# LoRA block kernel on eight cores: gathers held back in GpSimd's queue, and the identity added into two diagonal squares of w0 by GpSimd

## The chip, the cores and the metric

The kernel runs on all 8 cores of one Trainium2 chip. Each core takes 8 of the 64 sequences and all of the weights. The time is the device time of the slowest core in microseconds (us); several executions are taken and their median is given.

## What is computed

Two residual stages, each with a low-rank (LoRA) part whose matrices are picked for each sequence by an index:

```python
def _L0_cond_ref(x, adapter_ids, base_weight, base_bias, lora_A_w, lora_B_w):
    result = jnp.einsum('bsd,od->bso', x, base_weight) + base_bias
    h = jnp.einsum('bsd,brd->bsr', x, lora_A_w[adapter_ids])
    return result + jnp.einsum('bsr,bor->bso', h, lora_B_w[adapter_ids])
...
    def lora_add(base, inp, A, B):
        t = jnp.einsum('bri,bni->bnr', A[layer_idx][lora_indices], inp)
        return base + jnp.einsum('bor,bnr->bno', B[layer_idx][lora_indices], t) * SCALE
    gate = lora_add(jnp.einsum('bnh,fh->bnf', x, W_gate), x, A_gate, B_gate)
    up = lora_add(jnp.einsum('bnh,fh->bnf', x, W_up), x, A_up, B_up)
    act = jax.nn.silu(gate) * up
    down = lora_add(jnp.einsum('bnf,hf->bnh', act, W_down), act, A_down, B_down)
...
x = x + _L0_cond_ref(x, itok_B_6_15, ...)
x = x + _L1_cond_ref(x, ..., itok_B_2_6, 0)
```

x is 64 x 32 x 512, so a core has 256 tokens of 512 features. The hidden width is 1376, padded to 11 blocks of 128. The rank is 16, so the low-rank rows of a core's 8 sequences fill 128 partitions.

## The kernel before

It is written with one instruction list for each engine and semaphores between them. Features lie on partitions and tokens along the free dimension, so that x is four tiles of 128 x 256. Each product of TensorE is exact enough for float32 by splitting both factors: `hi` is the value cast to the reduced type float32r (ScalarE), `lo` is the rest (VectorE subtracts, helper `rest`, L384), and three products lo*hi, hi*lo, hi*hi are summed (`mm3`, L549). So each weight tile passes DMA, then ScalarE, then VectorE, then TensorE.

**First layer.** w0 is four tiles of 128 x 512 (the first in two halves). TensorE's list (from L655) has w0's tiles 0 and 1, four transposes of the gathered rows `a0_raw` (L661), eight products of the identity with x that add the residual x into the four banks `out_bank` (L665), the rank products with a0 (L669), tile 2, eight transposes of the gathered rows `agu_rows` (`agu_transposes`, L589), half of tile 3, eight transposes of the gathered rows `ad_rows` (`ad_transposes`, L594), the rest of tile 3 and the low-rank part `b_rows` (L565), and the last three transposes of `ad_rows`. ScalarE and VectorE then make `x1_parts`, the first layer's result with its bias, in four pieces (L325, L467).

**Second layer.** For each of 11 blocks j: gate and up products (`gu_weights`, 24 products), their low-rank part (`gu_ranks`, 6), silu on ScalarE, times up on VectorE (`h_raw`), its split, and the down products of block j - 2 (`down_ranks`, 2, and `down_rows`, 12). The first blocks run ahead: gate and up of blocks 0 to 2, with the rank products for gate and up between them (L711), then `gu_ranks` of all three, then block 3. The first product of block 3 waits for `h_raw` of block 0, whose bank it takes over.

**What sets the order of the data.** All DMA queues share the core's DMA engines. SyncE's queue (SP) brings the row numbers, w0, a mask table of 128 x 256 (which rank row belongs to which token) and the 33 pieces `ffn_raw` of 256 KB. ScalarE's queue brings x in three pieces and `const_sb` (a 128 x 128 identity and the bias). GpSimd (POOL) issues six gathers, whose rows are chosen by index: a0 (256 KB), a_gu (512 KB), b0 (256 KB), a_d (704 KB), b_first (512 KB), b_rest (1152 KB). After each it bumps the semaphore `gathered`, and SP holds w0's tile 2 and the ffn pieces numbered 0, 2, 4 and 7 until 1, 2, 4, 5 and 6 gathers are issued (L204); the last gather waits for the gate piece of block 1 (L236). Each VectorE and ScalarE list is a fixed order too, so an instruction there waits for those written ahead of it.

## Time and profile before

| what | us |
|---|---|
| median of 3 runs (90.25 to 91.17) | 90.28 |
| the profiled execution, its own time | 90.28 |
| its span, first to last instruction, slowest core (core 1) | 88.7 |
| spans of the eight cores | 87.9 to 88.7 |
| TensorE busy (products) | 77.5, 87% of the span |
| VectorE, ScalarE, GpSimd busy | 51.8, 44.6, 6.7 |

The span is what the trace tells of; between it and the execution's own time lie 1.6 us of start and end that the trace has no instructions in. Busy time of TensorE is that of overlapping products, so the start to start distance of products is the better measure of its pace.

### The profile page before, as it was taken

How to read it: one execution, taken by the hardware profiler on the slowest of the kernel's cores; microseconds unless marked ns; L12 is line 12 of the kernel's file. 1: busy time of each engine (PE TensorE's matmuls, PEld its weight loads, DVE VectorE, ACT ScalarE, POOL GpSimd, SP SyncE). 2: the span in 40 equal slices, each digit the busy share in tenths (PEclk: the TensorE clock that was granted, in tenths of full speed). 3: DMA queues.
4: the chain of work that ended last, by engine and by line, in shares of the span. 5: the costliest groups of instructions: out<-in, count | busy, mean ns of one | idle time of the engine just before them, and what ended most of it. 6: DMA issues, size and time to landing. Idle time of an engine off the chain costs nothing.

```text
span 88.7 us, 1974 instructions; the slowest of 8 cores (87.9 to 88.7 us)
## 1 busy us (share of the span) xinstructions
PE 77.5 (87%) x619; PEld 76.3 (86%) x619; DVE 51.8 (58%) x109; ACT 44.6 (50%) x101; POOL 6.7 (8%) x16
## 2 busy tenths in 40 slices
PE   0007999959999999799999999999999999999970
PEld 0006899959999999699999999999999999999960
DVE  2022555476995395899999919868292421625330
ACT  0633624387890575768977728274470503433140
POOL 0098600000400000000000000000000000000000
DMA  0779999999529789999999920000000000000014
GB/s 1 159 203 285 218 336 288 296 303 369 211 74 337 201 269 302 362 305 315 296 349 343 368 107 4 0 0 7 0 4 0 0 0 0 0 7 0 0 68 168
DMA packets 7513, 14.54 MB, mean 164 GB/s; under 512 B 976, under 2 KB 2000, under 8 KB 7376
## 3 DMA queue, kind: packets, MB, share of 16 engines
q1 hardware_dynamic: 6192, 10.36, 36.7%
q0 software_dynamic: 736, 3.47, 12.5%
q10 hardware_dynamic: 576, 0.59, 2.9%
q8 instruction: 5, 0.08, 0.4%
q14 instruction: 4, 0.03, 0.1%
HBM read 13.90 MB, written 0.52 MB: 163 GB/s over the span
## 4 chain that ended last, share of the span: by engine, by line
PE 56%; DMA 28%; POOL 5%; issue 4%; POOLq 1%; DVE 1%; ACT 1%; SPq 0%; DVEq 0%; ACTq 0%
PE gu_bank L547 34%; DMA ffn_raw<-ffn_dram 25%; PE out_bank L547 20%; POOL a_raw L217 3%; DMA rows_sb<-rows_dram 3%; PE rank_bank L547 2%; POOLq L51 1%; POOL b_raw L217 1%; ACT wgu_hi L258 1%; POOL tick L221 1%; DVE x_raw L541 1%; DVE h_raw L417 0%; ACT silu_sb L285 0%; SPq L206 0%; DVE rows_sb L433 0%
## 5 line engine op out<-in xcount | busy, mean ns | idle before, releaser
L547 PE MATMUL gu_bank<-x_parts,wgu_hi 128*128 128x256 f32 x176 | 25.3, 284 | 0.5 <-DVE h_raw L417 0.5
L547 PEld LDWEIGHTS gu_bank<-x_parts,wgu_hi 128*128 128x128 f32 x176 | 23.0, 192 | 0.7 <-issue 0.7
L547 PE MATMUL out_bank<-h_parts,wd_hi 128*128 128x256 f32 x88 | 16.4, 283 | 0.0
L384 DVE TENSOR_TENSOR wgu_lo<-ffn_raw,wgu_hi 128x512 fp32r<-128x512 f32 x22 | 15.1, 689 | 2.0 <-ACT wgu_hi L258 1.3
L547 PE MATMUL gu_bank<-x_parts,wgu_lo 128*128 128x256 f32 x88 | 15.2, 284 | 0.0
L258 ACT CAST wgu_hi<-ffn_raw 128x512 fp32r<-128x512 f32 x22 | 13.6, 622 | 1.2 <-DMA ffn_raw<-ffn_dram 1.1
L547 PEld LDWEIGHTS out_bank<-h_parts,wd_hi 128*128 128x128 f32 x88 | 13.7, 192 | 0.0
L547 PEld LDWEIGHTS gu_bank<-x_parts,wgu_lo 128*128 128x128 f32 x88 | 12.6, 192 | 0.0
L547 PE MATMUL out_bank<-h_parts,wd_lo 128*128 128x256 f32 x44 | 12.5, 283 | 0.0
L417 DVE TENSOR_TENSOR h_raw<-gu_bank,silu_sb 128x256 f32<-128x256 f32 x11 | 4.6, 422 | 11.6 <-ACT silu_sb L285 11.6
L285 ACT ACTIVATE silu_sb<-gu_bank 128x256 f32<-128x256 f32 x11 | 4.2, 381 | 13.7 <-PE gu_bank L547 13.7
L547 PE MATMUL out_bank<-x_hi,wgu_hi 128*128 128x256 f32 x16 | 4.5, 374 | 7.0 <-ACT x_hi L301 6.5
L547 PEld LDWEIGHTS out_bank<-x_hi,wgu_hi 128*128 128x128 f32 x16 | 3.2, 254 | 7.5 <-issue 7.5
L547 PEld LDWEIGHTS out_bank<-h_parts,wd_lo 128*128 128x128 f32 x44 | 8.4, 192 | 0.0
L384 DVE TENSOR_TENSOR wd_lo<-ffn_raw,wd_hi 128x512 fp32r<-128x512 f32 x11 | 7.5, 686 | 0.8 <-ACT wd_hi L270 0.8
L291 ACT CAST h_parts<-h_raw 128x256 fp32r<-128x256 f32 x11 | 4.5, 408 | 5.3 <-DVE h_raw L417 5.3
L270 ACT CAST wd_hi<-ffn_raw 128x512 fp32r<-128x512 f32 x11 | 6.8, 618 | 0.4 <-PE out_bank L547 0.3
L384 DVE TENSOR_TENSOR wgu_lo<-w_raw,wgu_hi 128x512 fp32r<-128x512 f32 (+1 forms) x5 | 2.9, 583 | 6.0 <-ACT wgu_hi L305 4.2
L547 PE MATMUL gu_bank<-tgu_hi,bgu_lo 128*128 128x256 f32 x22 | 6.2, 283 | 0.0
L547 PE MATMUL gu_bank<-tgu_lo,bgu_hi 128*128 128x256 f32 x22 | 6.2, 283 | 0.0
L547 PE MATMUL gu_bank<-tgu_hi,bgu_hi 128*128 128x256 f32 x22 | 6.2, 283 | 0.0
L384 DVE TENSOR_TENSOR h_parts<-h_raw,h_parts 128x256 fp32r<-128x256 f32 x11 | 4.7, 425 | 1.6 <-ACT h_parts L291 1.6
(105 smaller groups left out, 117.4 us busy)
## 6 DMA issues: line engine op xcount, KB each, us to landing
ffn_raw<-ffn_dram SPq DMA_DIRECT2D x33, 256.0 KB, 10.5
w_raw<-w_dram SPq DMA_DIRECT2D x3, 256.0 KB, 7.1
x_raw<-x_dram ACTq DMA_DIRECT2D x2, 128.0 KB, 3.4
w_raw<-w_first_dram SPq DMA_DIRECT2D x2, 128.0 KB, 5.0
x_raw<-x_dram ACTq DMA_DIRECT2D x1, 256.0 KB, 6.2
out_dram<-x_raw SPq DMA_DIRECT2D x1, 256.0 KB, 2.3
out_dram<-x_raw SPq DMA_DIRECT2D x2, 128.0 KB, 1.8
mask_sb<-mask_dram SPq DMA_DIRECT2D x1, 128.0 KB, 8.3
```

The source lines that it names most:

```text
L51: with ctx:
L217: nc.gpsimd.indirect_dma_start(dst, None, table, bass.IndirectOffsetOnAxis(rows.bitcast(U32), 0)).then_inc(arrived, 16)
L221: nc.gpsimd.memset(tick[:, n:n + 1], 0.0).then_inc(gathered, 1)
L258: nc.scalar.copy(wgu_hi[j % WRING][:, s], ffn_raw[:, j, s]).then_inc(wgu_hi_ready, 1)
L270: nc.scalar.copy(wd_hi[j % RING][:], ffn_raw[:, j, 2]).then_inc(wd_hi_ready, 1)
L285: nc.scalar.activation(silu_sb[j % RING][:], gu_tile(j, 0), ACT.Silu).then_inc(silu_ready, 1)
L291: nc.scalar.copy(h_parts[j % RING][:, 0], h_raw[j % RING][:]).then_inc(h_hi_ready, 1)
L384: return nc.vector.tensor_tensor(lo, raw, f32(hi), ALU.subtract)
L417: nc.vector.tensor_tensor(h_raw[j % RING][:], gu_tile(j, 1), silu_sb[j % RING][:], ALU.mult).then_inc(h_raw_ready, 1)
L541: nc.vector.tensor_scalar(out_sb[:, m, :], out_tile(m), bias_sb[:, m:m + 1], None, ALU.add).then_inc(out_odd_ready, 1)
L547: return nc.tensor.matmul(out, w, v, start=start, stop=stop, skip_group_check=True)
```

## The change

Five things change together.

1. GpSimd makes the identity and the mask itself, ahead of its gathers, by a memset and three `affine_select`. The mask's transfer (128 KB) and the identity's (64 KB) go; the bias (2 KB) is brought alone.
2. GpSimd adds the identity into the diagonal squares of w0's tiles 2 and 3 once they have landed, so that their product with x holds the residual. The four identity products for the outputs 2 and 3 go. ScalarE splits these tiles once they are added to (`w0_folded`).
3. The gathers' order is a0, b0, a_gu, and then, held back: a_d after the first gate piece has landed, b_first after up of block 1, b_rest after up of block 3. SP waits for GpSimd once only (w0's tile 2, after a0's gather); the ffn pieces are not held.
4. x's first and last pieces go to SP's queue and w0's first half to ScalarE's; x's second piece is issued by ScalarE behind its table load.
5. All 11 transposes of `ad_rows` move out of the first layer to three places between the gate and up products, into other banks, and ScalarE's and VectorE's lists follow.

```diff
@@ SyncE
             sp.dma_start(rows_sb[:], t["rows"]).then_inc(rows_in, 16)
-            sp.dma_start(w0_raw[:, 0, HALVES[0]], t["w0_first"][0]).then_inc(w0_first_in[0], 16)
+            load_x(0)
             sp.dma_start(w0_raw[:, 0, HALVES[1]], t["w0_first"][1]).then_inc(w0_first_in[1], 16)
             load_w0(1)
+            load_x(2)
             sp.wait_ge(gathered, 1)
             load_w0(2)
             load_w0(3)
-            sp.dma_start(mask_sb, t["mask"]).then_inc(mask_in, 16)
+            sp.dma_start(bias_sb, t["bias"]).then_inc(bias_in, 16)
...
-            for n, (j, s, arrived) in enumerate(pieces):
-                if n in (0, 2, 4, 7):
-                    sp.wait_ge(gathered, {0: 2, 2: 4, 4: 5, 7: 6}[n])
+            for j, s, arrived in pieces:
@@ GpSimd
+            nc.gpsimd.memset(mask_sb, 1.0).then_inc(ones_ready, 1)
+            pool.wait_ge(ones_ready, 1)
+            nc.gpsimd.affine_select(ident_raw, mask_sb[:, 0:P], [[-1, P]], ALU.is_equal, 0.0, base=0,
+                                    channel_multiplier=1).then_inc(ident_raw_ready, 1)
+            nc.gpsimd.affine_select(band_sb, mask_sb, [[-R, NSEQ], [0, SEQ]], ALU.is_ge, 0.0, base=0,
+                                    channel_multiplier=1).then_inc(band_ready, 1)
+            pool.wait_ge(band_ready, 1)
+            nc.gpsimd.affine_select(mask_sb, band_sb, [[R, NSEQ], [0, SEQ]], ALU.is_ge, 0.0, base=R - 1,
+                                    channel_multiplier=-1).then_inc(mask_ready, 1)
...
             pool.wait_ge(row_ready, 1)
             gather(a0_raw[:], a0_in, t["a0"], ids0)
-            issued(0)
+            nc.gpsimd.memset(tick[:], 0.0).then_inc(gathered, 1)
+            gather(b0_raw[:], b0_in, t["b0"], ids0)
             gather(a_raw[:, 0:2 * H], agu_in, t["a_gu"], ids1)
-            issued(1)
-            gather(b0_raw[:], b0_in, t["b0"], ids0)
-            issued(2)
+            for k in range(FIRST_FOLDED, KT):
+                own = w0_raw[:, k, k * P:(k + 1) * P]
+                pool.wait_ge(w0_in[k], 16)
+                nc.gpsimd.tensor_tensor(own, own, ident_raw, ALU.add).then_inc(w0_folded, 1)
+            pool.wait_ge(gate_in[0], 16)
             gather(a_raw[:, 2 * H:], ad_in, t["a_d"], ids1)
-            issued(3)
+            pool.wait_ge(up_in[1], 16)
             gather(b_raw[:, 0:cut], b_in[0], t["b_first"], ids1)
-            issued(4)
-            pool.wait_ge(gate_in[1], 16)
+            pool.wait_ge(up_in[3], 16)
             gather(b_raw[:, cut:], b_in[1], t["b_rest"], ids1)
@@ ScalarE, its order: w0_split(2) behind the copy of a0's transposes, t_split(1) ahead of b0's
+            w0_split(2)
             w0_split(3)
+            t_split(1)
             act.wait_ge(b0_in, 16)
             nc.scalar.copy(bw_hi[:], b0_raw[:]).then_inc(bw_hi_ready, 1)
-            t_split(1)
...
@@ TensorE
-            for m in range(KT):
+            for m in range(FIRST_FOLDED):
                 mm(out_tile(m), ident[:], x_lo[:, m])
                 mm(out_tile(m), ident[:], x_hi[:, m])
...
-            pe.wait_ge(ad_lo_ready, 3)
+            pe.wait_ge(agu_lo_ready, 2)
+            pe.wait_ge(ad_in, 16)
+            ad_transposes(0, 4)
             gu_weights(1, 0)
...
             last.then_inc(rankgu_done, 1)
+            pe.wait_ge(ad_lo_ready, 1)
+            ad_transposes(4, 8)
             gu_weights(1, 1)
-            pe.wait_ge(ad_lo_ready, 5)
+            pe.wait_ge(ad_lo_ready, 3)
             gu_weights(2, 0)
             gu_weights(2, 1)
+            pe.wait_ge(ranksum_ready, 1)
+            ad_transposes(8, J)
             pe.wait_ge(tgu_lo_ready, 2)
...
             gu_ranks(3)
+            pe.wait_ge(ad_lo_ready, 5)
             for j in range(2):
                 down_ranks(j)
```

GpSimd's list before, from its first gather on; `DMA` is a gather, `tick` the little memset that counts it for SP:

```order
L217 DMA a_raw<-a_dram,rows_sb 128x512 [waits row_ready]
L221 MEMSET tick 128x1
L217 DMA a_raw<-a_gu_dram,rows_sb 128x1024
L221 MEMSET tick 128x1
L217 DMA b_raw<-b_dram,rows_sb 128x512
L221 MEMSET tick 128x1
L217 DMA a_raw<-a_d_dram,rows_sb 128x1408
```

The same place now, with what stands ahead of it:

```order
L226 MEMSET mask_sb 128x256
L228 AFFINE_SELECT ident_raw<-mask_sb 128x128 [waits ones_ready]
L230 AFFINE_SELECT silu_sb1<-mask_sb 128x256
L233 AFFINE_SELECT mask_sb<-silu_sb1 128x256 [waits band_ready]
L223 DMA a0_raw<-a0_dram,rows_sb 128x512 [waits row_ready]
L240 MEMSET tick 128x1
L223 DMA b0_raw<-b0_dram,rows_sb 128x512
L223 DMA a_raw<-a_gu_dram,rows_sb 128x1024
L246 TENSOR_TENSOR w0_raw<-w0_raw,ident_raw 128x128 [waits w0_in2]
L246 TENSOR_TENSOR w0_raw<-w0_raw,ident_raw 128x128 [waits w0_in3]
L223 DMA a_raw<-a_d_dram,rows_sb 128x1408 [waits gate_in0]
```

Four instructions stand ahead of the first gather, b0's is now the second, a_gu's the third, and a_d's stands behind two additions and a wait for a landed weight piece.

TensorE before, around the end of the first layer (`w0_rows` of tile 3, the transposes of `ad_rows` at L596, and the low-rank part that begins with `bw_lo`):

```order
L547 MATMUL out_bank1<-x_hi,wgu_hi2 128x256
L596 MATMUL gu_bank0<-const_sb,a_raw 128x128 [waits ad_in]
L596 MATMUL gu_bank0<-const_sb,a_raw 128x128 x3
L596 MATMUL gu_bank1<-const_sb,a_raw 128x128 [waits agu_lo_ready]
L596 MATMUL gu_bank1<-const_sb,a_raw 128x128 x3
L547 MATMUL out_bank0<-t_hi,bw_lo 128x256 [waits bw_lo_ready,t_lo_ready]
```

and now:

```order
L569 MATMUL out_bank1<-x_hi,wgu_hi2 128x256
L569 MATMUL out_bank0<-t_hi,bw_lo 128x256 [waits bw_lo_ready,t_lo_ready]
L569 MATMUL out_bank0<-t_lo,bw_hi 128x256
L569 MATMUL out_bank0<-t_hi,bw_hi 128x256
L569 MATMUL out_bank2<-x_hi,wgu_lo2 128x256
```

Eight transposes and the wait for `ad_in` are gone from there. TensorE now, from the end of gate and up of block 0 (the last line of `x1_parts` with `wgu_hi0`) on:

```order
L569 MATMUL gu_bank0<-x1_parts,wgu_hi0 128x256 x2
L618 MATMUL gu_bank2<-ident_raw,a_raw 128x128 [waits agu_lo_ready,ad_in]
L618 MATMUL gu_bank2<-ident_raw,a_raw 128x128 x3
L569 MATMUL gu_bank1<-x1_parts,wgu_hi1 128x256 [waits wgu_hi_ready]
...
L618 MATMUL gu_bank2<-ident_raw,a_raw 128x128 [waits ad_lo_ready]
L618 MATMUL gu_bank2<-ident_raw,a_raw 128x128 x3
L569 MATMUL gu_bank1<-x1_parts,wgu_hi1 128x256 [waits wgu_hi_ready]
...
L569 MATMUL gu_bank2<-x1_parts,wgu_hi2 128x256 [waits ad_lo_ready,wgu_hi_ready]
```

The transposes stand behind block 0, behind the rank products and (three more, not shown) ahead of `gu_ranks`; the first product of block 2 waits for the split of the second batch, whose bank it takes.

## Rows read from the trace of the kernel before

**Rows 1.** The page's slices: TensorE busy tenths, GB/s, 40 slices of 2.2 us.

```profile
PE   0007999959999999799999999999999999999970
...
GB/s 1 159 203 285 218 336 288 296 303 369 211 74 337 201 269 302 362 305 315 296 349 343 368 107 4 0 0 7 0 4 0 0 0 0 0 7 0 0 68 168
```

**Rows 2.** Windows with TensorE alone: stretch, us, busy us (products), PEclk, DMA share, GB/s.

```profile
6.50:12.70 6.20, 5.68 (x24) 1.00 0.95 266
...
18.60:19.80 1.20, 0.27 (x4) 1.00 0.90 332
...
23.10:36.40 13.30, 12.84 (x108) 1.00 0.77 233
...
36.40:86.00 49.60, 49.51 (x410) 1.00 0.31 104
```

**Rows 3.** Chain of waits, in order of time: start, us, what.

```profile
1.07 2.30 DMA rows_sb<-rows_dram
...
24.48 9.63 DMA ffn_raw<-ffn_dram
```

**Rows 4.** Timeline of GpSimd: start, us, what, idle time ahead of it and its releaser.

```profile
4.50 1.09 POOL L217 DMA_INDIRECT a_raw<-a_dram,rows_sb  x1 [3.81 <-DVE rows_sb L433]
...
5.86 0.94 POOL L217 DMA_INDIRECT a_raw<-a_gu_dram,rows_sb  x1 [0.16 <-issue]
...
7.07 0.95 POOL L217 DMA_INDIRECT b_raw<-b_dram,rows_sb  x1 [0.16 <-issue]
...
22.99 0.94 POOL L217 DMA_INDIRECT b_raw<-b_rest_dram,rows_sb  x1 [12.44 <-DMA ffn_raw<-ffn_dram]
```

**Rows 5.** VectorE: the row numbers (timeline), and a memset of 128x256 (by tile).

```profile
3.47 0.16 DVE L433 SCALAR_TENSOR_TENSOR rows_sb<-rows_sb 128x2 int32<-128x2 int32 x1 [1.70 <-DMA rows_sb<-rows_dram]
...
L533 DVE MEMSET b_raw<- x1: 272/272/272, 57.1 to 57.1; 128x256 f32 x1
```

**Rows 6.** Timeline of ScalarE and VectorE behind the rank products.

```profile
29.52 0.37 ACT L339 COPY ranklo_sb<-rank_bank 128x256 f32<-128x256 f32 x1 [3.11 <-PE rank_bank L547]
...
29.99 0.42 DVE L482 TENSOR_TENSOR ranksum_sb<-rank_bank,ranklo_sb 128x256 f32<-128x256 f32 x1 [2.10 <-ACT ranklo_sb L339]
```

**Rows 7.** DMA issues: gathers, median us from issue to landing.

```profile
b_raw<-b_dram,rows_sb POOLq DMA_INDIRECT x1, 8.7
...
a_raw<-a_d_dram,rows_sb POOLq DMA_INDIRECT x1, 11.4
...
b_raw<-b_rest_dram,rows_sb POOLq DMA_INDIRECT x1, 8.4
```

**Rows 8.** Windows with DMA: the last two columns are DMA share and GB/s.

```profile
0.00:12.00 12.00, 4.98 (x20) 4.45 (x21) 3.52 (x9) 4.53 (x10) 5.62 (x14) 1.00 0.71 184
...
12.00:16.00 4.00, 4.00 (x33) 3.96 (x33) 1.98 (x3) 1.65 (x4) 0.00 (x0) 1.00 1.00 308
```

**Rows 9.** Timeline of TensorE, ScalarE and VectorE, 17 to 24 us.

```profile
17.10 1.03 PE L591 MATMUL gu_bank<-const_sb,a_raw 128*128 128x128 f32 x8
...
19.77 1.07 PE L596 MATMUL gu_bank<-const_sb,a_raw 128*128 128x128 f32 x8 [0.93 <-DMA a_raw<-a_d_dram,rows_sb]
...
20.60 0.36 PE L547 MATMUL out_bank<-t_hi,bw_lo 128*128 128x256 f32 x1
...
17.95 1.07 ACT L274 CAST agu_hi<-gu_bank 128x512 fp32r<-128x512 f32 x2
...
18.90 0.63 ACT L258 CAST wgu_hi<-ffn_raw 128x512 fp32r<-128x512 f32 x1
...
21.79 0.68 DVE L384 TENSOR_TENSOR wgu_lo<-ffn_raw,wgu_hi 128x512 fp32r<-128x512 f32 x1
...
22.39 1.79 DVE L467 SCALAR_TENSOR_TENSOR x_parts<-out_bank,const_sb,x_parts 128x256 fp32r<-128x256 f32 x4
...
23.07 0.36 PE L547 MATMUL gu_bank<-x_parts,wgu_lo 128*128 128x256 f32 x1
```

**Rows 10.** Waits in total: who for whom, us, times, longest.

```profile
PE gu_bank L547 <- DVE h_raw L417: 0.5, 1, 0.5
```

More of the change, by code:

```diff
@@ L218, in gather @@
                                              ).then_inc(arrived, 16)
-            def issued(n):
-                nc.gpsimd.memset(tick[:, n:n + 1], 0.0).then_inc(gathered, 1)
+            nc.gpsimd.memset(mask_sb, 1.0).then_inc(ones_ready, 1)
[7 more added lines that the diff above has]
+                                    channel_multiplier=-1).then_inc(mask_ready, 1)
             ids0, ids1 = rows_sb[:, 0, 0:1], rows_sb[:, 0, 1:2]
@@ L499, in _ @@
             wgu_rest(3, 0)
+            wgu_rest(3, 1)
+            ad_rest(3)
+            ad_rest(4)
             for j in range(J):
@@ L777 @@
     place = np.arange(P, dtype=np.int32)[:, None]
-    own = np.arange(P)[:, None] // R == np.arange(TOK)[None, :] // SEQ
     shared = {
@@ L782 @@
         "ffn": np.stack([gate, up, down], axis=1),
-        "mask": own.astype(np.float32),
-        "const": np.concatenate([np.eye(P, dtype=np.float32), v["L0_cond_base_bias"].reshape(KT, P).T], axis=1),
+        "bias": v["L0_cond_base_bias"].reshape(KT, P).T,
         "a0": v["L0_cond_lora_A_w"].reshape(-1, H),
```

90 lines of the change are left out of this document (46 added, 44 removed).

## The prediction

> **What bounds the kernel now.** I read the page's slices first. TensorE is at 9 tenths from the fifth slice to the last but one; only the first slices and one at 18 us are lower [rows 1]. The windows say how much is left: from 36.4 to 86 us, 410 products fill 49.51 of 49.60 us, 0.121 us each, so nothing is to be had there but products taken out [rows 2]. The idle time lies ahead of it: TensorE has no product before 6.5 us, 24 of them take 6.2 us from there to 12.7 (0.26 each, twice the later pace; the granted clock reads 1.00 there too), it is busy for 0.27 of the 1.2 us from 18.6, and 0.46 of the 13.3 us from 23.1 are idle [rows 2]. The chain of waits says who is behind the last of these: a piece of ffn_raw that SP issues only at 24.48, since it is held until the gather of 22.99 is issued, which itself has waited 12.4 us for another piece to land [rows 3, 4]. The page shows what that costs the transfers: 211 and 74 GB/s in the slices from 22 us, against 300 around them [rows 1]. So the kernel is a steady TensorE stream from the first product of gate and up at 23.07, behind a first layer bound by arrivals. I count the change by how much earlier that product starts, and by what is added behind it.
>
> **The start of gate and up.** *The tables.* GpSimd's first gather starts at 4.50, 0.87 us after its row numbers are ready at 3.63 [rows 4, 5]. Ahead of it now stand a memset of 128x256 and selects of 128x128, 128x256 and 128x256, from about 1.1 us, when the engines' lists begin [rows 3]. No row shows a select. Lower bound, at VectorE's rates (memset 0.27, subtraction of 256 columns 0.42) [rows 5, 6]: 0.27 + 0.3 + 2 x 0.42 and two hand-overs of 0.15, 1.7 us, done at 2.8: no delay. Upper bound, at GpSimd's dearest row, 1.09 for each select, with the 0.8 of its first gather ahead of each [rows 4]: 0.3 + 3 x 1.9 + 0.3, 6.3 us, done at 7.4: a delay of 3.7. I take 0.3, near the lower row, since these are plain passes over columns.
>
> *The third gather.* The gathers a0, b0, a_gu are served in order. The third of them before, b0, is issued at 7.07 and lands 8.7 later, at 15.8 [rows 4, 7]. Now a_gu is third, with the same bytes up to its end. The 0.19 MB of mask and identity no longer compete (0.6 us at the 308 GB/s of that stretch [rows 8]; I count 0.5), and the tables add 0.3: it lands at 15.6. b0, needed later by TensorE, comes earlier. So the transposes of a_gu, at 17.10 before [rows 9], can start at 15.6. TensorE's own work is ready by then: it has four identity products less, but these covered ScalarE's copy of a0's transposes (0.62 for 512 columns [rows 9]), so of their 0.48 us about nothing is won. The additions by GpSimd (0.3 to 1.1 each, bounds as above) lie between the landing of w0's last tile, about 13, and its first use at 16.5, with 1.3 us of ScalarE and VectorE behind them: hidden, with about 1 us to spare.
>
> *ScalarE and VectorE behind them.* ScalarE begins a_gu's two splits 0.7 behind the first transpose, 16.3; two of them take 1.07, VectorE follows 0.68 later and takes 1.29 to 18.2 [rows 9]. Then the two weight splits of block 0: VectorE 18.2 to 19.5. The wait for a_d (0.93) and eight transposes, 1.8 us from 18.6 on, and a_d's own splits no longer stand between [rows 2, 9]. VectorE's first piece of x1 starts at 19.4, and gate and up 0.68 behind it, as before (22.39 to 23.07) [rows 9]: 20.05. TensorE's low-rank part ends by 19.4, so this chain decides. Weights in time? Ahead of gate 0 stand 2.9 MB (x 0.5, w0 1.05, three gathers 1.05, itself 0.26). The windows give 12 x 184 GB/s, 2.2 MB, in the first 12 us and 308 GB/s from there [rows 8]: 2.9 MB by 14.3. A landing trails such a sum, since the DMA engines don't finish together; I take 15.8, and up 0 at 17. ScalarE wants them at 17.3 and 17.9: tight, but in time. Term: 23.05 - 20.05, **-3.0**.
>
> **What is added behind it.** The 11 transposes of a_d, eight of which took 0.83 (19.77 to 20.60) [rows 9], now all stand behind the start: **+1.2**. The first four want a_d landed. GpSimd issues it when gate 0 has landed, 0.8 later as with the last gather, at 16.6. The last gather took 8.4 us for 1.15 MB with the others done, of which some 3 us pass before bytes move (the slice from 24.2 us has 74 GB/s); a_d is 0.7 MB, so about 6.3: 22.9, when gate and up of block 0 end (20.05 + 24 x 0.12) [rows 1, 2, 4, 7]. Bounds are 0 and, at the 8.4 us of the bigger gather, 2.1; I take **+0.2**. The next four follow the rank products, and block 2 waits for their splits. Before, ScalarE's copy behind the rank products starts at 29.52 and VectorE's sum ends at 30.41 [rows 6]. Then two splits of 256 columns on VectorE (0.42 each, behind ScalarE's two of 0.4) end at 31.5, where TensorE is done with its four transposes and the 12 products of block 1 at 31.15: **+0.35** (0 to 0.8). The last wait, for h_raw of block 0, cost 0.5 before and was the late piece of block 3 [rows 3, 10]. That piece now lands by 27, as the queue no longer dries up. But ScalarE has two more splits and w_d's ahead of the silu, and these wait for the last transposes: by the durations in that order h_raw comes 0.5 behind TensorE's need. So this stall stays, with another cause: **0**. From block 3 on nothing changes: the transfers, ahead of before by the 2.2 us they stood still, feed 0.79 MB per 5.3 us, and b_rest, issued at about 27, lands at 36 for a use at 40.
>
> Sum: -3.0 + 1.2 + 0.2 + 0.35 = -1.25. The span of 88.7 becomes 87.45. The profiled execution's own time is 90.28, the median too, 1.6 above its span; so 89.0.
>
> **A rule to weigh.** The trace shows the first gather 0.8 us behind its release and the later ones 0.16 behind their predecessor [rows 4]: a first use costs some 0.7. The Trainium skill, GPSIMD Engine Reference, Instruction dispatch, says that the first call to a freshly loaded GpSimd library pays about 6 us for bringing in code. If that held for the select, an estimate by that page would put the tables at about 8.8 us and the kernel at about 94. No row here shows a select, so it is open; the gather, another of GpSimd's programs, shows a ninth of it.
>
> **Rivals.**
> *A, the tables hold the gathers up (slower).* A select pays for its first use and its columns, 1.9 us each; the tables are done at 7.4, all gathers and what hangs on them are 3.7 later instead of 0.3: 89.0 + 3.4 = 92.4. It decides against the change from a delay of 1.6 us, tables done after 5.3. For it: nothing but small memsets and gathers runs on GpSimd before. Against: the memset and select counts are small.
> *B, a_d comes late.* Held back, it shares the engines with unheld weight pieces: a share of 1.00 in the window to 16 us [rows 8]. With 8.4 us it lands at 25.0, TensorE waits 2.1 instead of 0.2: 90.9. With its own 11.4 of before [rows 7] it would be 28.0 and the time 93.9, but then it had two other gathers ahead.
> *C, the first weights come late.* Unheld or not, ffn pieces get the smaller part while gathers run. If up 0 lands at 20 instead of 17, its splits, x1 and the start of gate and up follow at 22.0: 91.0. For it: the margin is 1 us on ScalarE. Against: the sum of bytes.
>
> **How the numbers follow.** Forecast 0.62 (89.0; its own range 88.2 to 89.9, from the landing of a_gu by 0.6 either way and the small stalls); A 0.12; B 0.16; C 0.10. About 1% (0.9 us) is what a measurement here can tell from no change. Faster by over 1% is below 89.38: four fifths of the forecast's case, 0.50. Slower by over 1% is above 91.18: A and a good third of B, 0.18. The rest, 0.32, is within. The range reaches up to B and C and leaves most of A out: 88.0 to 91.6.
>
> **What would show it.** Right: gate and up start near 20 us; a_gu's transposes near 15.6 with GpSimd's first gather at 4.5 to 4.8; the wait for a_d gone from the first layer; no slice near 74 GB/s; stalls of TensorE below 0.6 each before 36 us; 615 products. Wrong: GpSimd's first gather after 5.5 (A); a wait for a_d over 1 us at the end of block 0 (B); ScalarE waiting for an ffn piece at 17 to 20 (C); or a later stream that is no longer closed.

## The result: 2.9% slower, and the profile after

The changed kernel takes 93.26 us (median of 4 runs, 92.24 to 93.62), the kernel before 90.27 on the same chip (4 runs, 90.16 to 91.17): ratio 1.029, 95% interval 1.019 to 1.040. Forecast were 89.0, with 91.6 as the upper end. The ratios and intervals here and below leave out runs well above a kernel's fastest or with a lower clock on half of the chip. The profiled execution took 92.24, with a span of 90.7 on the slowest core; the median core has 89.45, against 88.25 before.

GpSimd's timeline of the changed kernel, core 0 (compare [rows 4]):

```profile
1.06 0.31 POOL L226 MEMSET mask_sb<- 128x256 f32 x1 [0.36 <-POOLq L826]
1.51 0.29 POOL L228 TENSOR_SCALAR_AFFINE_SELECT ident_raw<-mask_sb 128x128 f32<-128x128 f32 x1
1.76 0.44 POOL L230 TENSOR_SCALAR_AFFINE_SELECT silu_sb<-mask_sb 128x256 f32<-128x256 f32 x1
2.33 0.45 POOL L233 TENSOR_SCALAR_AFFINE_SELECT mask_sb<-silu_sb 128x256 f32<-128x256 f32 x1
4.36 1.15 POOL L223 DMA_INDIRECT a_raw<-a_dram,rows_sb  x1 [1.58 <-DVE rows_sb L452]
...
7.07 0.95 POOL L223 DMA_INDIRECT a_raw<-a_gu_dram,rows_sb  x1 [0.30 <-issue]
11.94 0.45 POOL L246 TENSOR_TENSOR w_raw<-w_raw,ident_raw 128x128 f32<-128x128 f32 x1 [3.92 <-DMA w_raw<-w_dram]
12.82 0.46 POOL L246 TENSOR_TENSOR w_raw<-w_raw,ident_raw 128x128 f32<-128x128 f32 x1 [0.43 <-DMA w_raw<-w_dram]
15.87 1.23 POOL L223 DMA_INDIRECT a_raw<-a_d_dram,rows_sb  x1 [2.59 <-DMA ffn_raw<-ffn_dram]
```

The tables are done at 2.8 and the first gather is not late: it waits for VectorE's row numbers, as before. Gate 0 releases a_d's gather at 15.1, and it is issued at 15.87. The two additions cost 0.45 each and are hidden. DMA issues of the kernel before, core 1 (the first fence), and of the changed kernel, core 0 (the second); the last number is the us from issue to landing:

```profile
a_raw<-a_gu_dram,rows_sb POOLq DMA_INDIRECT x1, 8.9
```

```profile
b_raw<-b_dram,rows_sb POOLq DMA_INDIRECT x1, 7.8
...
a_raw<-a_gu_dram,rows_sb POOLq DMA_INDIRECT x1, 10.4
a_raw<-a_d_dram,rows_sb POOLq DMA_INDIRECT x1, 10.6
```

So a_gu lands at 7.07 + 10.4 = 17.5, and a_d at 15.87 + 10.6 = 26.5. TensorE's timeline, core 0 (compare [rows 9]); what the second column gives overlaps the next product, so the pace is the distance of two starts:

```profile
9.84 1.19 PE L569 MATMUL out_bank<-x_hi,wgu_hi 128*128 128x256 f32 x4 [1.74 <-ACT x_hi L317]
...
14.41 0.55 PE L569 MATMUL rank_bank<-x_hi,a0T_hi 128*128 128x256 f32 x1
...
17.95 1.03 PE L613 MATMUL gu_bank<-ident_raw,a_raw 128*128 128x128 f32 x8
...
22.36 0.35 PE L569 MATMUL gu_bank<-x_parts,wgu_lo 128*128 128x256 f32 x1 [0.50 <-DVE x_parts L488]
...
26.59 0.63 PE L618 MATMUL gu_bank<-ident_raw,a_raw 128*128 128x128 f32 x4 [1.13 <-DMA a_raw<-a_d_dram,rows_sb]
...
30.30 0.62 PE L618 MATMUL gu_bank<-ident_raw,a_raw 128*128 128x128 f32 x4
...
32.76 1.19 PE L569 MATMUL gu_bank<-x_parts,wgu_hi 128*128 128x256 f32 x8 [0.41 <-DVE a0T_lo L403]
```

And the chain of waits (compare [rows 3]):

```profile
7.03 8.07 DMA ffn_raw<-ffn_dram
...
15.87 10.59 DMA a_raw<-a_d_dram,rows_sb
...
26.59 0.63 PE gu_bank L618 x4
```

The chain of before ran through a late weight piece at 24.5 to 34. That piece is gone from it, and the page has no slice near 74 GB/s until the feed ends [rows 1]:

```profile
GB/s 3 204 153 248 303 325 286 349 295 341 323 317 332 370 336 287 285 289 309 319 321 70 2 7 0 4 0 0 7 4 0 0 0 0 0 7 0 0 79 152
```

Its place is taken by a_d: TensorE waits 1.13 at the end of block 0. All eight cores, from their timelines (us; "behind" is the span less the start of gate and up):

```
core                             0     1     2     3     4     5     6     7
before  transposes of a_gu    17.6  17.1  17.3  17.1  17.1  17.8  17.8  17.7
        gate and up start     22.8  23.1  22.7  23.4  22.7  22.9  22.9  23.5
        behind                65.1  65.6  65.3  65.0  65.3  65.3  65.4  65.0
after   rank products         14.4  12.9  13.5  11.9  13.7  12.9  13.6  11.9
        transposes of a_gu    18.0  17.3  16.5  16.9  16.7  17.5  16.7  17.9
        gate and up start     22.4  21.7  21.0  21.3  21.1  22.0  21.1  22.4
        behind                68.3  67.7  68.4  68.1  68.4  67.1  68.8  67.5
        of it waits for a_d    1.1   0.3   1.2   1.1   1.4   0     1.7   0.3
```

The start moved 1.4 us on the median core (22.9 to 21.5) where 3.0 were forecast, and what stands behind it grew by 1.8 (65.3 to 67.1) even without the waits for a_d, which come on top. The median core is 1.2 us longer (88.25 to 89.45), the slowest 2.0 (88.7 to 90.7). The other three runs of the changed kernel took 93.07 to 93.62. In each, the slowest core is one whose mean granted clock is 0.963 to 0.981, and it is 1.5 to 2.5 us behind the median core of its run. The experiments ask for each part's share.

### The profile page after: what moved, and what is told of

Same layout as the page of the kernel before. It is cut to its first block, busy times and chain, and to the rows that moved or that the text cites. A ratio compares the mean times of both kernels' runs of the same rounds, so it can differ in the third digit from the quotient of the medians.

```text
span 90.7 us, 1970 instructions; the slowest of 8 cores (89.1 to 90.7 us)
## 1 busy us (share of the span) xinstructions
PE 79.2 (87%) x615; PEld 77.6 (86%) x615; DVE 51.7 (57%) x109; ACT 44.4 (49%) x101; POOL 8.8 (10%) x17
## 4 chain that ended last, share of the span: by engine, by line
PE 66%; DMA 23%; issue 3%; POOL 1%; SPq 1%; DVE 1%; ACT 0%; DVEq 0%; ACTq 0%; POOLq 0%
PE gu_bank L569 40%; PE out_bank L569 19%; DMA a_raw<-a_d_dram,rows_sb 12%; DMA ffn_raw<-ffn_dram 9%; PE rank_bank L569 4%; DMA rows_sb<-rows_dram 2%; POOL a_raw L223 1%; PE gu_bank L618 1%; SPq L194 1%; DVE x_raw L563 1%; SPq L207 0%; DVE a0T_lo L403 0%; ACT a0T_lo L295 0%; PE rank_bank L618 0%; DVE rows_sb L452 0%
## 5 line engine op out<-in xcount | busy, mean ns | idle before, releaser
L569 PE MATMUL out_bank<-h_parts,wd_hi 128*128 128x256 f32 x88 | 16.4, 283 | 0.0
L403 DVE TENSOR_TENSOR wgu_lo<-ffn_raw,wgu_hi 128x512 fp32r<-128x512 f32 x22 | 14.8, 687 | 1.0 <-issue 0.4
L569 PEld LDWEIGHTS out_bank<-h_parts,wd_hi 128*128 128x128 f32 x88 | 13.7, 192 | 0.0
L301 ACT ACTIVATE silu_sb<-gu_bank 128x256 f32<-128x256 f32 x11 | 4.2, 383 | 14.1 <-PE gu_bank L569 14.1
```

Of the source, the lines that this page charges most:

```text
L301: nc.scalar.activation(silu_sb[j % RING][:], gu_tile(j, 0), ACT.Silu).then_inc(silu_ready, 1)
L403: return nc.vector.tensor_tensor(lo, raw, f32(hi), ALU.subtract)
L569: return nc.tensor.matmul(out, w, v, start=start, stop=stop, skip_group_check=True)
```

## The experiments

Ratios are to the kernel before on the same chip. Kernels e9 to e12 shared one chip, which lowered the clock of every kernel in mid-stream, the one before too (91.94 us there); they are compared among each other only.

### The order of the gathers: e1, e2, e7

e1 takes a_d's gather out of the hold; e2 puts a_gu ahead of b0; e7 does both.

```diff
 e1, e7:
+            gather(a_raw[:, 2 * H:], ad_in, t["a_d"], ids1)
             for k in range(FIRST_FOLDED, KT):
...
-            pool.wait_ge(gate_in[0], 16)
-            gather(a_raw[:, 2 * H:], ad_in, t["a_d"], ids1)
 e2, e7:
-            gather(b0_raw[:], b0_in, t["b0"], ids0)
             gather(a_raw[:, 0:2 * H], agu_in, t["a_gu"], ids1)
+            gather(b0_raw[:], b0_in, t["b0"], ids0)
```

> The changed kernel with a_d's gather issued right behind a_gu's, not held for the first gate piece. Theory H (the hold is what comes out late): the wait of TensorE for a_d at the end of block 0 (0.3 to 1.7 us on seven of eight cores after the change) goes to 0; a_d lands near 20; gate 0 and up 0 land 1 to 2 us later (their queue gets the smaller part while a gather runs) but gate and up still start at 21 to 22.5; spans 0.5 to 1.2 below the changed kernel's (median of the cores 88.6 against 89.5), time about 92. Rival W (the weights come late instead): gate and up start 1 us later or more and the gain is nothing.

> The changed kernel with the gathers in the order of before: a0, a_gu, b0. Theory O (a_gu's late landing sets the start of gate and up, 21.5 in the middle of the cores where I had forecast 20.05): a_gu lands at 15 or earlier instead of 16 to 17.8, its transposes start near 15 to 15.5, b0 lands near 16 to 17 and its split still fits; gate and up start 0.5 to 1.5 earlier, span down by as much, time 92 to 92.5. Rival B (b0 then decides): low-rank part waits for b0's rest, which comes at 18.5 to 19; no gain.

> The changed kernel with a_d issued ahead of the additions as in e1, and a_gu second as in e2. Both theories together: a_gu lands by 14.5, a_d by 20.5, gate and up start near 21.3 (e2) instead of 22.1 (e1), no wait for a_d, no core below 0.99: ratio 0.985 to 0.992. Rival (up 0 decides the start, not a_gu: in e1 it landed at 17.6 to 18.2): start stays at 22, ratio 0.996 as e1.

e1: 91.22 against 91.28, ratio 0.996 [0.992, 1.001]. The wait for a_d is gone on all cores, though gate and up start at 21.1 to 22.7 (median 22.1), later than in the changed kernel. There a_d's gather is in flight beside what the first layer waits for, which may be why; no run isolates it. e2: 95.22 against 91.28, no interval, the slowest of all without an added pause, where 92 to 92.5 were expected. a_gu lands at 13.0 to 14.8 instead of 15.9 to 17.8, but the start moves by 0.3 only (median 21.2), and TensorE waits 1.4 to 3.4 us for a_d, whose gather is issued 1.4 us later than in the changed kernel (median 16.4 against 15.0), since gate 0 lands later. e7: ratio 1.005 [1.001, 1.008], start at 21.06, 66.8 to 67.6 behind it; the start came as expected, the ratio of 0.985 to 0.992 did not.

So with the transposes where the change puts them, the held gather of a_d costs about the whole 2.9%: without the hold 1.029 becomes 0.996 (e1), and e2's 1.043 (medians of all runs) becomes 1.005 (e7). An early a_gu is worth 0.3 us of start in the changed kernel and 1.1 where a_d is early too (22.1 in e1, 21.06 in e7), and in neither case does the ratio fall. The table shows why it is not more. On the even cores TensorE comes from the rank products to the transposes of a_gu in 3.0 to 3.5 us with no wait between; before it was 14.16 to 17.10 on core 1, also without one. a_gu had landed at 5.86 + 8.9 = 14.8 then. So TensorE's own first layer sets those transposes before, and on the even cores of the changed kernel. On its odd cores TensorE is ready at 15.0 to 16.0 and waits 1.3 to 2.9 us for a_gu.

e7 shows the next bound. There the transposes start at 15.5 on the median core, as forecast for the change, and gate and up still only at 21.06. On six cores it is 5.3 to 5.8 us from one to the other instead of 4.4: TensorE waits 0.8 to 1.0 for the split of b0, now the third gather, and ScalarE waits up to 0.8 for up 0, here on core 2:

```profile
19.09 0.62 ACT L273 CAST wgu_hi<-ffn_raw 128x512 fp32r<-128x512 f32 x1 [0.81 <-DMA ffn_raw<-ffn_dram]
```

Core 0 of e2 shows something else: windows with the granted clock (PEclk), around a wait of 3.0 us for a_d that ends at 26.7:

```profile
23.00:26.00 3.00, 0.72 (x7) 0.52 (x5) 0.00 (x0) 0.00 (x0) 0.00 (x0) 1.00 0.99 286
26.00:26.70 0.70, 0.00 (x0) 0.01 (x1) 0.00 (x0) 0.00 (x0) 0.00 (x0) 0.98 0.91 322
26.70:30.20 3.50, 3.48 (x17) 3.50 (x18) 1.61 (x3) 1.62 (x3) 0.94 (x1) 0.52 1.00 318
30.20:33.00 2.80, 2.80 (x27) 2.80 (x27) 0.62 (x2) 0.73 (x3) 0.00 (x0) 1.00 1.04 339
```

In the 3.5 us behind the wait the granted clock is 0.52, the lower level (1.2 of 2.4 GHz), and TensorE gets through 17 products where 29 would fit at 0.12 each. The wait costs its 3.0 and about 1.4 more. The eight cores of this run fall in two groups: behind waits for a_d of 2.5 to 3.4 us four of them show such a stretch, behind waits of 1.4 to 1.95 us the other four show none.

### Other parts undone: e3 to e6, e10

```diff
 e3: x's pieces back on ScalarE's queue, w0's halves on SyncE's
 e4:
...
-                nc.gpsimd.tensor_tensor(own, own, ident_raw, ALU.add).then_inc(w0_folded, 1)
...
-            for m in range(FIRST_FOLDED):
+            for m in range(KT):
 e5: the kernel before, with GpSimd's tables alone
 e6: gathers and holds of ffn pieces as before (a0, a_gu, b0, a_d, b_first; SP held)
 e10: e5, with
-                    sp.wait_ge(gathered, {0: 2, 2: 4, 4: 5, 7: 6}[n])
...
+            pool.wait_ge(up_in[1], 16)
             gather(b_raw[:, 0:cut], b_in[0], t["b_first"], ids1)
...
-            pool.wait_ge(gate_in[1], 16)
+            pool.wait_ge(up_in[3], 16)
             gather(b_raw[:, cut:], b_in[1], t["b_rest"], ids1)
```

> The changed kernel with x on ScalarE's queue and both halves of w0's first tile on SP's, as before. Theory C (the early first product followed by a gap is what delays the rise of TensorE's pace on some cores: 0.21 us a product until 15.6 on core 0, and lets one core fall back in other runs): the gap between w0's tile 0 and tile 1 shrinks from 1.7 to under 1 us, the pace rises by 12 to 14 us on all cores, no core's granted clock is below 0.99 in any run, and the time is 1 to 2 us below the changed kernel's 93.3. Rival N (where the pace rises is chance, the cores' clocks fall back for another reason): clocks below 0.99 appear in some runs as with the changed kernel, time 93 as well.

> The changed kernel with all eight identity products and without GpSimd's two additions. Theory H and O: the folding is not on the path (four products fill a wait for ScalarE's copy; additions end 2 us before they are needed), so no difference beyond 0.3 us: spans 89 to 90.7, time 93. Rival F (folding costs): GpSimd's additions delay the splits of w0's tiles 2 and 3 and with them the whole chain; time down 1 us or more. Rival S (folding saves its 0.5): time up by 0.5.

> The kernel before with only part 1 of the change: GpSimd makes identity and mask, their transfers go. The changed kernel's tables were done by 2.8 us, so no gather is delayed. Expectation: a0, a_gu and b0 land 0 to 0.5 earlier, spans down 0 to 0.5, ratio 0.994 to 1.0. Rival: the 0.19 MB are worth their full 0.6 us on the way to gate and up: ratio 0.993 or lower.

> The changed kernel with part 3 undone: gathers in the order and with SP's holds of before, all else as changed (tables, folding, x on SP's queue, transposes of a_d behind block 0). Theory H (the held-back a_d costs a wait of 1 to 3 us, and the lower clock that follows a long one): the wait for a_d is gone, no core's granted clock below 0.99, a_gu lands by 15, but gate 0 and up 0 only by 18.5 and 20.5, so gate and up start at 22 to 22.5; transposes +1.2: spans 88.5 to 89.5, time as before within 1%. Rival: without part 3 the change is as slow as with it (ratio 1.02 or more), then the moved transposes are the cause.

> The kernel before with two things alone: GpSimd's tables made first, and the gathers in the order a0, a_gu, b0, a_d, none of them nor the first ffn pieces held (b_first behind up 1, b_rest behind up 3). The transposes of a_d stay in the first layer; nothing is folded. Theory (the transposes moved behind the first layer, with the waits beside them, are what the changed kernel loses; an early a_gu is worth 1 to 1.5 us of start): gate and up start at 22.0 to 22.6 instead of 22.9, the stretch from there to the end is 65.2 to 65.8 as before, spans 87.3 to 88.0, ratio 0.990 to 0.998. Rival (unheld pieces and gathers slow each other so that w0, gate 0, up 0 or a_d come late whatever the order of the transposes): the transposes of a_d wait 0.5 us or more on some cores, start at 23 or later, ratio 1.00 to 1.015, with a low-clock core in some runs.

e4: 1.031 [1.022, 1.040], near the changed kernel's own ratio: folding is neutral within the 1% that these intervals can tell. e5: 1.001 [0.997, 1.005]: the tables are neutral. e3: 1.017 [1.008, 1.026], lower than the changed kernel's, but the intervals overlap; waits for a_d of 0 to 1.7. e6: 1.031 [1.025, 1.038]. That felled my theory that the held a_d is all of it. With the order of before no core waits for a_d, but SP's pieces are held behind the gathers again, ScalarE waits for up 0 until 19.1 to 20.9 on four cores, and TensorE waits up to 1.95 us for x1, which stands behind the split of up 0. Before, that lateness was covered by the transposes of a_d and their wait, which stood ahead of gate and up. In e6 the time is lost on single cores: the median core of its profiled execution has a start of 21.3 and 67.0 behind it, together 88.3 as before (88.25), while the slowest two are at 90.2 and 90.1; one starts at 22.8, the other has the wait of 1.95 and a mean clock of 0.981.

e10 (1.014 [1.003, 1.025]) was slower than the forecast 0.990 to 0.998, and its trace gives a reason beside the chip that lowered all clocks. It issues b_first only behind up of block 1, as the changed kernel does, but ScalarE's list is the old one, in which the first copy of b_first stands ahead of the weight splits of block 2. So ScalarE stands idle for 3.7 to 6.5 us on every core, here on core 4:

```profile
31.31 0.40 ACT L266 CAST bgu_hi<-b_raw 128x256 fp32r<-128x256 f32 x1 [6.39 <-DMA b_raw<-b_first_dram,rows_sb]
```

TensorE then waits 0.6 to 2.3 us for a weight split on six cores. Two cores waited 0.5 us or more for a_d again (1.1 and 0.6). e10 therefore says nothing on what the holds alone are worth, and no other run undoes them with the transposes in their old place: that stays open.

### The transposes alone: e8, e13

e8 puts the transposes of a_d later (the first behind the rank products). e13 undoes all but the tables and the place of the transposes.

```diff
 e8:
             last.then_inc(wgu_used, 2)
+            gu_weights(1, 0)
             pe.wait_ge(agu_lo_ready, 2)
-            pe.wait_ge(ad_in, 16)
-            ad_transposes(0, 4)
-            gu_weights(1, 0)
...
             last.then_inc(rankgu_done, 1)
+            pe.wait_ge(ad_in, 16)
+            ad_transposes(0, 4)
+            gu_weights(1, 1)
...
```

> The changed kernel, a_d still held for gate 0, with its transposes moved on: the first four behind the rank products, the next behind the first half of block 2, the last behind its second half. So TensorE asks for a_d 3.3 us later (about 26.5 on core 0, where it landed at 26.5 with the change) and block 2 waits for the first split only. Theory H: waits for a_d under 0.5, no core below 0.99, spans 1.0 to 1.6 below the changed kernel's (88.0 to 89), ratio 0.985 to 0.995. Rival (a late a_d is only one of several late things): another wait, for b_first or for a piece of block 2, takes its place and the ratio stays above 1.01.

> The changed kernel with the gathers and holds, the x queue and the eight identity products as before: what is left of the change are GpSimd's tables and the 11 transposes of a_d (with their splits) behind the first layer. Theory: gate and up start 1.2 us earlier (21.7 instead of 22.9) as the transposes no longer stand ahead of them, and the stretch from there to the end is 1.24 (transposes) + 0.4 (wait for their splits) longer than before's 65.3, so 67.0; spans 88.4 to 89.0, ratio 1.002 to 1.009. Rival (with nothing to fill the time TensorE only waits for the last splits of x's layer or for gate and up 0, and starts at 22.3 or later): spans 89.3 and more, ratio 1.012 to 1.02, with waits of over 1 us in front of the gate/up products and a core that loses clock in most runs.

e8: 1.016 [1.007, 1.025], no wait for a_d, but 67.4 to 67.8 behind the start: two waits of 0.3 for splits stand there instead of one of 0.4, and the rest of the difference to the changed kernel's 67.1 is not explained. e13: 1.011 [1.006, 1.017], between theory and rival. Behind the start stand 67.0 us, as forecast. The start itself has a median of 21.9, not 21.7, with waits for x1 of 0.3 to 2.3 us and on one core 2.9 for a weight split; in 6 of 12 runs one core has a clock of 0.981 or 0.982 (2 of 23 of before). The ratio rests on five runs without such a core, at 91.2 to 92.2; the median of all twelve, 92.74, is 2.1% above that of all runs of the kernel before, 90.83. So the change of place alone costs 1% in the one kind of run and more in the other: TensorE's first layer gets 1.2 us shorter, ffn pieces don't come earlier for it (ScalarE waits 0.6 to 2.2 us for up 0 on five cores), and the transposes are paid in the closed stream.

### Does a long wait cost clock? e11, e12, e15

The kernel before, with a pause in its steady stream that nothing else explains: TensorE waits behind the rank products of block 8 for memsets of GpSimd.

```diff
+            pool.wait_ge(gu_done, 9)
+            pool.wait_ge(a0_in, 16)
+            for i in range(8):                                    # 3 in e12, 5 in e15
+                nc.gpsimd.memset(a0_raw[:, 0:TOK], 0.0).then_inc(paused, 1)
+                pool.wait_ge(paused, i + 1)
...
                 gu_ranks(j)
+                if j == 8:
+                    pe.wait_ge(paused, 8)
```

> The kernel before with an artificial pause: behind the rank products of block 8 TensorE waits until GpSimd has written eight memsets of 128x256 one after the other (estimate 8 x 0.3 to 0.4 us from when block 8's gate and up are done, so a wait of 2 to 3 us). Nothing is read from them. Theory (the length of an idle stretch decides whether the granted clock falls): behind the pause a stretch of about 3.4 us stands at a granted clock of about 0.5 on every core, and the time is the pause plus 1.5 to 2 us above before. Rival (the falls seen so far come from the chip's load or from the start of the kernel, not from idle time): granted clock 1.0 behind the pause, time above before by the pause alone (2 to 3 us).

> The same with three memsets (a pause of about 0.5 to 1.2 us). Theory: the granted clock stays at 1.0 on every core and the time is above before by the pause alone, 0.5 to 1.2 us. Rival (any pause in a steady stream costs clock): a stretch near 0.5 behind it as well, 1.5 to 2 us more than the pause.

> The kernel before with the artificial pause made of five memsets, a wait of about 2.6 us (3.9 with eight, 1.9 with three). Theory, from the kernels so far, in which waits of about 1.9 to 3 us stood ahead of each fall: some or all cores show a stretch at 0.5 of the granted clock behind it. Rival (the fall needs a wait near 3.9): no core does.

The waits, from the timelines of core 0 of e12, e15 and e11, in this order:

```profile
70.85 0.48 PE L553 MATMUL rank_bank<-h_parts,a0T_lo 128*128 128x256 f32 x2 [1.71 <-POOL a_raw L243]
```

```profile
69.29 0.62 PE L553 MATMUL rank_bank<-h_parts,a0T_lo 128*128 128x256 f32 x2 [2.57 <-POOL a_raw L243]
```

```profile
72.80 0.48 PE L553 MATMUL rank_bank<-h_parts,a0T_lo 128*128 128x256 f32 x2 [3.86 <-POOL a_raw L243]
```

And the windows behind them, same order:

```profile
71.00:74.40 3.40, 3.40 (x30) 3.40 (x31) 1.04 (x2) 0.62 (x1) 0.00 (x0) 1.00 0.00 0
```

```profile
71.40:75.00 3.60, 3.60 (x27) 3.60 (x26) 0.69 (x1) 0.62 (x1) 0.00 (x0) 0.80 0.00 0
```

```profile
72.80:76.20 3.40, 3.40 (x18) 3.40 (x19) 0.00 (x0) 0.42 (x1) 0.00 (x0) 0.58 0.00 0
```

Behind 3.86 us all eight cores fall towards the lower level; behind 2.57, five of eight; behind 1.71, none. Core 1 of e15 is one of the three that kept their clock; the same stretch, behind the same wait of 2.6 us:

```profile
71.40:75.00 3.60, 3.60 (x33) 3.60 (x32) 0.69 (x1) 0.62 (x1) 0.00 (x0) 1.00 0.00 0
```

That is 33 products where core 0 gets through 27. e11 lies 3.84 us above e12 on the same chip, of which 2.15 are the longer pause: the fall costs 1.7, with some tenths of uncertainty, as each has four runs that spread by about 1. In e15 the five cores with a fall have 69.1 to 69.8 us behind the start of gate and up, the three without 67.6 to 68.4: 1.3 on their medians. Theory held, and the rival of e11 (load or the start of the kernel, not idle time) is refuted: the pause is the only edit, and the fall stands behind it. Length alone does not decide. A wait of 1.9 us stood ahead of a fall in e4, e5 and e6 (one core each), while e2 has two of 1.94 and 1.95 without one; other short waits stood near some of them, and which of them counted is open.

### How much of the change hangs on it? e9, e16

The waits of the changed kernel filled with products into a bank that is overwritten later: 10 ahead of the wait for a_d (e9), or 14 there and 6 ahead of gate and up (e16).

```diff
 e16 (e9 has the second part alone, with range(10)):
+            pe.wait_ge(agu_lo_ready, 2)
+            for n in range(6):
+                mm(gu_bank[2][:, 0:TOK], ident[:], x_hi[:, n % KT], start=True, stop=True)
             for k in range(KT):
                 pe.wait_ge(x1_lo_ready, k + 1)
...
+            for n in range(14):
+                mm(gu_bank[2][:, 0:TOK], ident[:], x_hi[:, n % KT], start=True, stop=True)
             pe.wait_ge(ad_in, 16)
             ad_transposes(0, 4)
```

> The changed kernel with ten more identity products (into the third gate/up bank, overwritten later) ahead of TensorE's wait for a_d. They add 10 x 0.107 = 1.1 us of work, which lies inside the wait where the wait is 1.1 us or more and costs up to 0.8 us where it is 0.3. Theory (a TensorE that has stood idle long enough in front of a_d loses clock behind it, and the slowest core's 1.7 to 2 us come from that): the wait shrinks to 0 to 0.7 us on every core, no stretch with a granted clock near 0.5 stands behind it, and the time is 0.5 to 1.5 us under the changed kernel's 93.3, ratio 1.01 to 1.025 against before, although there is more work in it. Rival (the granted clock falls for reasons outside the kernel): it falls as often as in the changed kernel, and the time is the same or up to 0.8 us more, ratio 1.03 to 1.04.

> The changed kernel with 6 filler products ahead of the first gate/up product and 14 ahead of the wait for a_d (2.1 us of work in all). Theory: no core's clock falls; the median core is 0.3 to 0.8 us behind the changed kernel's 89.5 to 90.0, but the slowest core is no longer 1.5 to 2 us behind the median one, so the time is 92.0 to 93.0, ratio 1.018 to 1.030, no more than that of the changed kernel in spite of 2.1 us more work. Rival (the fall is chance, or costs nothing on the slowest core): the time is the changed kernel's plus 0.8 to 2 us, ratio 1.037 to 1.05.

e9 tells nothing: 1.018 [0.999, 1.036] on the chip that lowered all clocks. e16: 92.90, ratio 1.024 [1.015, 1.033], on a good one. In its three runs at 92.56 to 92.99 no core is below 0.996, where the changed kernel had a core at 0.963 to 0.981 in 3 runs of 4. Its cores are 89.5 to 91.4 long there: the median core is about 1.4 us slower than the changed kernel's (91.05 against 89.6), the slowest some 0.6 faster than in the changed kernel's three runs with a fall. 2.1 us more work, and not more time. The intervals of the two ratios overlap, so no gain is shown. That the falls vanish with the idle time fits a price that pays for the filler; three runs each, on different chips, don't measure it.

### A version that keeps the early start: e14, e17, e18

e7 still waits 0.4 us for splits of a_d, because their transposes use a gate/up bank. The next three keep e7's gathers. e14 puts the transposes into the output banks. These hold the first layer's sums, so e14 overwrites the sums of three of the four output tiles; its work and order are whole. e17 computes everything: seven transposes go to the upper halves of the output banks, which nothing else uses, as a transposing product that doesn't start a group. e18 is e17 with e3's queues.

```diff
 e14:
-        adT_bank = [gu_bank[2], gu_bank[2], rank_bank]
+        adT_bank = out_banks[0:3]
...
-            pe.wait_ge(ad_lo_ready, 1)
...
-            pe.wait_ge(ad_lo_ready, 3)
...
-            pe.wait_ge(ranksum_ready, 1)
 e17:
+        adT_home = [gu_bank[2]] + [b[:, TOK:] for b in out_banks]
...
+                        last = nc.tensor.matmul(adT_home[n][:, cols(j - begin)], ad_rows[:, j], ident_raw,
+                                                start=(j == 0), stop=False, is_transpose=True, skip_group_check=True)
...
             gu_weights(1, 1)
-            pe.wait_ge(ad_lo_ready, 3)
+            pe.wait_ge(ad_lo_ready, 1)
             gu_weights(2, 0)
```

> The changed kernel with a_d gathered early, a_gu second, and the transposes of a_d written into three output banks that stand empty then, so that no product waits for their splits. Theory: start of gate and up at 21.05 (as with both gathers early), stretch behind it 66.6 (65.3 + 1.24, no wait of 0.4), spans 87.5 to 88.1, ratio 0.996 to 1.002 beside the 1.0047 of the kernel with the two gathers alone. Rival (the wait is only moved to the next consumer, as it was when the transposes were put later): the stretch stays at 67.0 or more, ratio 1.004 to 1.01.

> The changed kernel with a_d early, a_gu second, and seven of the eleven transposes of a_d in the upper halves of the output banks, which nothing else uses (the first four stay in the third gate/up bank, whose wait is for a split long done). No wait for a split is left in the stream and the whole output is computed. Theory: as in the run with the output banks' lower halves, spans 87 to 88, ratio 0.990 to 0.999. Rival (the gain there came from something else, or ScalarE and VectorE stand in TensorE's way in those banks): ratio 1.002 to 1.008, as with early gathers alone.

> The same, with x's pieces on ScalarE's queue and w0's halves on SyncE's as in the kernel before. Theory (the order of the first DMAs moved the first product 1.6 us forward but not what the gate/up products wait for): the start of gate and up and the ratio stay within 0.3 us and 0.4% of the run above. Rival 1 (the earlier first product counts): the start is 0.4 to 1 us later, ratio 0.5 to 1.2% higher. Rival 2 (in the changed kernel undoing it was worth about 1%, 1.017 against 1.029): ratio 0.5 to 1% lower.

e14: 90.02, ratio 0.994 [0.990, 0.999]. e17: 89.91 against 90.68, 0.994 [0.990, 0.998]: the only whole kernel whose interval lies under 1. Behind the start stand 66.5 us on the median core, 1.2 more than before: the transposes and nothing else. The start has a median of 21.5. e18: 0.997 [0.993, 1.001]; the intervals overlap, so whether the queues matter is not settled. A gain of 0.6% is what these parts give where the changed kernel was forecast at 1.4. Even with both waits gone the start is 1.5 us later than forecast (21.5, not 20.05). On e17's slowest core, which sets its time, small waits come on top:

```profile
PE gu_bank L568 <- DVE x_parts L487: 1.3, 1, 1.3
...
PE gu_bank L568 <- DVE tgu_lo L402: 0.4, 1, 0.4
```

## Why the prediction was wrong, point by point

Three steps failed: the start of gate and up came half as early as forecast, the held gather of a_d was priced at 6.3 us and took 10.6, and nothing was counted for the core that comes last, whose clock can fall behind a long wait.

- **What bounds the kernel: right.** The stream of TensorE from the first product of gate and up, and what stands behind it, decide. From the third block on the stream stayed closed at 0.12 a product, and the kernel has 615 of them, as forecast. The page's other low slice of before, near 36 us, is the stall for h_raw, which my reading of the slices passed over.
- **The tables, +0.3: 0.** The lower bound, done at 2.8, was exact. The selects cost 0.29 for 128 columns and 0.44 for 256. Rival A fell. The rule weighed is the Trainium skill's (GPSIMD Engine Reference, Instruction dispatch): about 6 us for the first call to a freshly loaded kernel of GpSimd. The trace shows no such cost here: the first select took 0.29 us and started at 1.51.
- **The landing of a_gu, 15.6: 15.9 to 17.8, 17.5 on core 0, the first failed step.** I took the time of b0, the third gather of before, 8.7 us from issue, "with the same bytes up to its end". It took 8.9 to 10.7. In the kernel before the ffn pieces were held, in parts, until the gathers were issued; now they are in flight beside them, and I counted only what stood ahead in the gathers' own order. That this is what made it late is argued, not isolated. It binds the odd cores.
- **"TensorE's own work is ready by then": true on the odd cores (15.0 to 16.0), wrong on the even ones (16.5 to 17.95).** I read the transposes at 17.10 as bound by a gather and never looked for that wait; there is none. They stand 2.94 behind the rank products, which TensorE's first layer reaches at 14.2 on core 1 of the kernel before, and at 11.9 to 14.4 in the changed one.
- **The chain behind the transposes, 4.45: 4.41 (17.95 to 22.36), but only while they are late.** In e7 they start at 15.5, as forecast, and the start is 21.06, not 20.05. There b0's split and up 0 bind, which the forecast had "in time" at 17. So the term of -3.0 needed more than an early a_gu, and none of the experiments reached it: -1.4 on the median core, -0.7 from the slowest of the one kernel to core 0 of the other, and no median start before 21.0 in the kernels with early gathers (e7, e14, e17, e18).
- **Behind it.** The transposes +1.2: 1.2 (e14, e17). The wait for splits ahead of block 2, +0.35: 0.41 on every core. The unchanged stall of 0.5 for h_raw, "another cause": gone. Transposes and splits are 1.6 of the 1.8 measured; the forecast had 1.55. The other 0.2 is not traced.
- **The wait for a_d, +0.2: 0 to 1.7, median 1.1.** This is rival B, and its sign, a wait over 1 us at the end of block 0, stands on five cores. The gather took 9.1 to 10.8 us, 10.6 on core 0, between the 8.4 and the 11.4 that the rival names, where the forecast scaled the last gather by bytes to 6.3. By that alone the wait would be over 4 us; it is shorter because gate 0 landed earlier than forecast (a_d's gather is issued at 14.1 to 16.3, not 16.6) and gate and up started 0.9 to 2.3 us later than forecast. The argument of rival B (a share of 1.00 in the window) was in the profile, and the forecast's case did not use it.
- **A term that was missing:** the granted clock. A wait was priced at its length; behind one of 2.5 us and more most cores also lose clock, which costs 1.3 to 1.7 more (e2, e15, e11). With eight cores, and the time that of the slowest, one such core is enough. It would account for the 1 us between the profiled 92.24 and the median, but the three runs with a low clock have no trace, so which wait stood ahead is not seen.
- **Sum.** Forecast 89.0. Start +1.6 on the median core, a_d +0.9, the rest behind it +0.2: 2.7, where the median core itself came out 2.45 above its forecast (+1.2 instead of -1.25). The slowest core is 1.25 us behind the median one in the profiled execution and 1.5 to 2.5 in the others, against 0.45 before: +0.8 to +2.1. Together 92.2 to 93.6, measured 92.24 to 93.62. The last item is read from the cores of four runs and not isolated by an experiment.

## What to carry to other kernels

Before an arrival is called the bound of an engine, look for the wait on it in that engine's own row. If there is none, an earlier arrival buys nothing, and the step in front of it is the bound. Look on every core: here one half was bound by its own list, the other by the arrival, and behind both the next arrivals stood 1 us away. A transfer that loses its hold is faster only at the price of those it now shares with: price a gather's landing from the row whose company is the same, not the one whose bytes are. When an issue is moved, look for every list in which its landing is waited for: one copy in an old place cost e10 up to 6.5 us of ScalarE. Work that fills a wait costs nothing where it stands; moved into a closed stream it costs its length, and the wait it filled may open.

## What the hardware showed that was not expected

TensorE's granted clock fell from 2.4 to 1.2 GHz behind a single wait in mid-stream: 3.86 us on all eight cores, 2.57 on five, 1.71 on none, at a price of 1.3 to 1.7 us. It is not strict: core 7 of the changed kernel waited 2.91 us for a_gu, and its mean granted clock is 1.000:

```profile
17.91 1.06 PE L613 MATMUL gu_bank<-ident_raw,a_raw 128*128 128x128 f32 x8 [2.91 <-DMA a_raw<-a_gu_dram,rows_sb]
```

```profile
core 7: 89.8 us, clock 1.000
```

In the first layer products come every 0.21 us, until 15.6 on core 0 of the changed kernel, against 12.2 on core 1 and 13.9 on core 0 before, though the clock column reads 1.00 there. What makes them slow is not shown. But an earlier first product bought nothing: in e1 the four cores that have theirs at 5.0 reach the rank products at 13.7 to 14.3, the four that have it at 6.4 to 6.7 already at 12.8 to 13.4. The changed kernel shows the same (4.8 to 5.1 and 13.5 to 14.4 on the even cores, 5.75 to 6.3 and 11.9 to 12.9 on the odd ones). The early ones also wait longer behind w0's first tile, 0.8 to 1.75 us against at most 0.6; which of the two counts is open. On the chip of e9 to e12 a third value stood in the records, here core 0 of e12:

```profile
45.00:54.00 9.00, 9.00 (x70) 9.00 (x69) 5.76 (x12) 5.05 (x12) 0.00 (x0) 0.81 0.77 267
```

Seventy products in 9 us are 0.129 each, against 0.120: the pace is 7% lower, the recorded clock 19%.
